# Moving a product from GpSimd to VectorE and LayerNorm's sums to ScalarE

## What was changed

The product du = delta * u leaves GpSimd's list and stands in VectorE's. VectorE's bn_stats and bn_aggr are dropped; ScalarE copies each half's rows in two pieces and takes the row sums along, and makes squared deviations with their row sums, from which mean and variance follow in small instructions. The last two units get tables of their own for the row work, the last half's gate transposes and output projection go to the dA banks, and its waits are set to match. All slots are set anew. The issue of the first weight load on ScalarE stands behind a wait for GpSimd's constants.

```diff
-DU_GP = (54, 55, 55, 62)
...
+DU_DVE = (53, 53, 58, 58)
...
-FIRST_DU_GP = (21, 36, 69, 69)
...
+FIRST_DU_DVE = (23, 29, 64, 73)
...
+V1_ACT = ((17, 17, 18), (21, 22, 26))
+V2_ACT = ((48, 53, 58), (77, 79, 82))
+
+END_O_PE = ((9, 12), (14, 14), (43, 44), (82, 82))
...
+END_F1_PE = ((23, 27, 29, 31), (43, 44, 48, 52), (61, 62, 65, 75), (105, 107, 110, 113))
...
-SHIFTS = (16, -33, -2)
...
-def due_rows(s, q, tasks, last=None):
+def due_rows(s, q, tasks, end):
 
     found = []
     for w in (s - 2, s - 1, s):
         for p in range(2) if 0 <= w < UNITS else ():
-            special = 2 * w + p - (2 * LAST - 1)
-            if last and w == LAST:
-                slots = last[p]
-            elif last is None and special >= 0:
-                slots = [at + SHIFTS[special] for at in tasks[0]]
+            if w < LAST - 1:
+                slots, at = tasks[p], QS * (s - 1 - w) + q
             else:
-                slots = tasks[p]
-            found += [(w, p, c) for c, at in enumerate(slots) if QS * (s - 1 - w) + q == at]
+                slots, at = end[2 * (w - LAST + 1) + p], QS * (s - LAST) + q
+            found += [(w, p, c) for c, slot in enumerate(slots) if slot == at]
     return found
...
-            return pa[:] if g == LAST and half and b else pb[:]
+            return dA[:, b, :] if g == LAST and half else pb[:]
+
+        def o_bank(w, p):
+
+            return dA[:, 2, :] if (w, p) == (LAST, 1) else pb[:]
...
-                    for v, c in due(s, q, DU_GP, first=FIRST_DU_GP):
-                        gp.wait_ge(s_delta, KT * v + c + 1)
-                        at = slot_of(v, c)
-                        nc.gpsimd.tensor_tensor(du[:, at, c % 2, :], delta[:, at, c % 2, :], u[:, at, c % 2, :],
-                                                ALU.mult).then_inc(s_du, 1)
...
-            def moments(mv, nm, rs, s_eps):
-
-                nc.scalar.activation(nm, mv[:, :, 0], ACT.Copy, scale=-1.0)
-                nc.scalar.activation(rs, mv[:, :, 1], ACT.Identity, bias=eps[:, 0:1]).then_inc(s_eps, 1)
+            def copy_rows(rows, bank, sums, s_e):
+
+                for t in range(2):
+                    nc.scalar.activation(rows[:, t, :], bank[:, t * DM:(t + 1) * DM], ACT.Copy,
+                                         accum_out=sums[:, t:t + 1]).then_inc(s_e, 1)
+
+            def deviations(rows, nm, rs, s_var):
+
+                for t in range(2):
+                    nc.scalar.activation(dev[:, t, :], rows[:, t, :], ACT.Square, bias=nm[:, t:t + 1],
+                                         accum_out=rs[:, t:t + 1]).then_inc(s_var, 1)
...
+            act.wait_ge(s_const, 4)
             act.dma_start(winT[:, :, 0:DI], winT_d.rearrange("(c p) n -> p c n", p=P)[:, :, 0:DI]).then_inc(s_win, 16)
...
-                        nc.scalar.activation(x1[:, p].rearrange("p t m -> p (t m)"), pb[:], ACT.Copy).then_inc(s_e1, 1)
...
+                        copy_rows(x1[:, p], o_bank(w, p), sum1[:, p], s_e1)
...
+                    for w, p, part in due_rows(s, q, V1_ACT, END_V1_ACT):
+                        m = 2 * w + p
+                        if part == 0:
+                            act.wait_ge(s_e1, 2 * m + 2)
+                            nc.scalar.activation(nm1[:, p], sum1[:, p], ACT.Copy,
+                                                 scale=-1.0 / DM).then_inc(s_mean1, 1)
+                        elif part == 1:
+                            act.wait_ge(s_mean1, m + 1)
+                            deviations(x1[:, p], nm1[:, p], rs1[:, p], s_var1)
+                        else:
+                            act.wait_ge(s_var1, 2 * m + 2)
+                            nc.scalar.activation(rs1[:, p], rs1[:, p], ACT.Identity, bias=eps[:, 0:1],
+                                                 scale=1.0 / DM).then_inc(s_eps1, 1)
...
+                    for v, c in due(s, q, DU_DVE, first=FIRST_DU_DVE):
+                        at = slot_of(v, c)
+                        dve.wait_ge(s_delta, KT * v + c + 1)
+                        nc.vector.tensor_tensor(du[:, at, c % 2, :], delta[:, at, c % 2, :], u[:, at, c % 2, :],
+                                                ALU.mult).then_inc(s_du, 1)
...
-                    for w, p, part in due_rows(s, q, R1_DVE, LAST_R1_DVE):
-                        m = 2 * w + p
-                        if part == 0:
-                            dve.wait_ge(s_e1, m + 1)
-                            row_stats(x1[:, p], stats1[:, p], s_st1)
-                        else:
-                            dve.wait_ge(s_st1, 2 * m + 2)
-                            row_moments(stats1[:, p], mv1[:, p], s_var1)
...
-                        if g == LAST and half and b:
-                            pe.wait_ge(s_hid, WT * (2 * g + 1))
-                        elif b:
-                            pe.wait_ge(s_gate, 2 * H + 1)
-                        elif g == 0:
-                            pe.wait_ge(s_u, KT)
-                            if half:
-                                pe.wait_ge(s_gate, 2)
-                        elif half == 0 or g == LAST:
-                            pe.wait_ge(s_e2, 2 * g + 1 if half else 2 * g - 1)
-                        else:
-                            pe.wait_ge(s_e2, 2 * g)
+
+                        if g < LAST or half == 0:
+                            if b:
+                                pe.wait_ge(s_gate, 2 * H + 1)
+                            elif g == 0:
+                                pe.wait_ge(s_u, KT)
+                                if half:
+                                    pe.wait_ge(s_gate, 2)
+                            else:
+                                pe.wait_ge(s_e2, 4 * g if half else 4 * g - 2)
...
+                        out = o_bank(w, p)
+                        if (w, p) != (LAST, 1):
+                            pe.wait_ge(s_gate, 4 * w + (2 if w == LAST else 4))
                         if p and w < LAST:
-                            pe.wait_ge(s_e1, 2 * w + 1)
+                            pe.wait_ge(s_e1, 4 * w + 2)
                         at = p * PW + t * P
                         for c in range(KT):
-                            mm(pb[:, t * DM:(t + 1) * DM], zg[:, c, at:at + P], woT[:, c, :], c == 0, False)
+                            if (w, p) == (LAST, 1) and c % 2 == 0:
+                                pe.wait_ge(s_gate, 4 * w + 3 + c // 2)
+                            mm(out[:, t * DM:(t + 1) * DM], zg[:, c, at:at + P], woT[:, c, :], c == 0, False)
                         for a in range(MT):
-                            last = nc.tensor.matmul(pb[:, t * DM + a * P:t * DM + (a + 1) * P],
...
                         elif p:
-                            pe.wait_ge(s_gate, 4 * UNITS)
+                            pe.wait_ge(s_hid, WT * (2 * w + 1))
...
+                        if (w, p) == (LAST, 1):
+                            pe.wait_ge(s_e2, 4 * w + 2)
```

More of the change, by code:

```diff
@@ L34 @@
 POOL_STATES = (0, 2, 4, 6, 8, 10, 12), (0, 2, 4, 6, 8, 10, 12)
[L38 to L42, removed]
-DU_GP = (54, 55, 55, 62)
-FIRST_X_PE, FIRST_X_ACT = (1, 7, 7, 15), (9, 9, 14, 16)
+X_PE, X_ACT = (0, 1, 7, 9), (3, 6, 13, 16)
@@ L45 @@
+CONV_PE, U_ACT = (1, 1, 2, 3, 11, 11, 14, 15), (10, 10, 20, 24)
+XD_PE, XD_ACT = (18, 19), 27
+DT_PE, DT_ACT = (31, 32, 35, 39), (36, 37, 38, 40, 40, 40, 43, 43, 45, 45, 47, 48)
+DT_DVE, LN_ACT, DELTA_DVE = (38, 39, 40, 41, 44, 47, 48, 49), (51, 51), (50, 50, 51, 51)
+DU_DVE = (53, 53, 58, 58)
+FIRST_X_PE, FIRST_X_ACT = (5, 6, 6, 7), (4, 4, 6, 9)
 FIRST_TAP_DVE = (0, 1, 2)
-FIRST_CONV_PE, FIRST_U_ACT = (15, 15), (12, 25, 28, 28)
-FIRST_DT_PE, FIRST_DT_ACT = (19, 22, 44, 47), (40, 42, 43, 43, 48, 52, 64, 64, 64, 64, 65, 65)
@@ L48 @@
-FIRST_DT_DVE, FIRST_LN_ACT, FIRST_DELTA_DVE = (8, 8, 10, 18, 62, 64, 65, 65), (52, 65), (23, 43, 65, 65)
-FIRST_DU_GP = (21, 36, 69, 69)
+FIRST_CONV_PE, FIRST_U_ACT = (9, 15), (11, 17, 23, 25)
+FIRST_DT_PE, FIRST_DT_ACT = (28, 39, 40, 58), (33, 34, 35, 33, 39, 50, 57, 58, 62, 58, 62, 64)
+FIRST_DT_DVE, FIRST_LN_ACT, FIRST_DELTA_DVE = (3, 3, 10, 16, 41, 48, 59, 61), (51, 64), (13, 17, 62, 66)
+FIRST_DU_DVE = (23, 29, 64, 73)
 XT_SP, ROWS_SP, XZ_SP = 20, 36, 40
-Z_PE, Z_ACT = (23, 23, 50, 55), (30, 30, 59, 63)
@@ L53 @@
[L53 to L67, removed]
-SHIFTS = (16, -33, -2)
+Z_PE, Z_ACT = (22, 22, 52, 54), (30, 30, 59, 59)
+LAST_Z_PE, LAST_Z_ACT = (1, 8, 18, 20), (20, 20, 28, 28)
+UD_ACT, OPEN_PE, EV_ACT = (-20, 8), 4, (40, 40)
+YT_PE, GATE_DVE = (35, 39), (41, 43)
+ACC_VE, ACC_POOL = 2, 5
@@ new lines @@
+O_PE, POW1_GP, N1_ACT = ((9, 9), (13, 13)), (21, 34), ((21, 23, 24), (34, 42, 43))
+T_PE, T_ACT = (19, 41), ((28, 28, 29), (45, 47, 48))
+F1_PE, F1_ACT = ((22, 27, 29, 31), (45, 46, 49, 52)), ((30, 31, 34, 36), (50, 51, 54, 56))
+F2_PE = ((32, 33, 33, 33), (54, 58, 61, 63))
+POW2_GP, N2_ACT, OUT_SP = (61, 91), ((70, 77, 94), (95, 112, 113)), (98, 121)
+E1_ACT, E2_ACT = (16, 21), (41, 65)
+V1_ACT = ((17, 17, 18), (21, 22, 26))
+V2_ACT = ((48, 53, 58), (77, 79, 82))
```

(108 more changed lines are left out.)

## What the kernel has to compute

```python
xz = x @ in_proj_w.T                       # 256 -> 2 * 512
xc, z = split(xz)
u = silu(causal_conv4(xc) + conv_b)
dt_low, B, C = split(u @ x_proj_w.T)       # 16, 16, 16
delta = softplus(dt_low @ dt_proj_w.T + 2 * dt_proj_b)
A = -exp(A_log)                            # 512 x 16
for l in range(1024):                      # for each of 512 channels and 16 states
    state = exp(delta[l] * A) * state + delta[l] * u[l] * B[l]
    y[l] = sum_over_states(state * C[l])
y = (y + u * D) * silu(z)
x1 = layernorm(x + y @ out_proj_w.T)       # (x - mean) / sqrt(var + 1e-5)
out = layernorm(x1 + relu(x1 @ w1 + b1) @ w2 + b2)   # 256 -> 1024 -> 256
```

## Where the time went without the edit

| what | before |
|---|---|
| median of three runs | 1020.75 us |
| the profiled execution | 1019.47 us, span 1017.3 us |
| GpSimd (POOL) busy | 920.4 us, 90%, 447 instructions |
| VectorE (DVE) busy | 898.7 us, 88%, 1298 |
| TensorE (PE) busy | 880.5 us, 87%, 4410 |
| ScalarE (ACT) busy | 816.1 us, 80%, 1490 |
| granted TensorE clock, mean | 0.949 |

### One profiled run, no edit

The page is one execution under the profiler, slowest core; times in us unless marked ns, Lnnn a source line. Parts: engine busy times, 40 slices in busy tenths (PEclk is TensorE's granted clock), DMA queues, the critical chain, the costliest instruction groups (busy, mean ns, idle before and its releaser), DMA issues. The chain is left out here.

```text
span 1017.3 us, 14513 instructions
## 1 busy us (share of the span) xinstructions
PE 880.5 (87%) x4410; PEld 638.5 (63%) x4410; DVE 898.7 (88%) x1298; ACT 816.1 (80%) x1490; POOL 920.4 (90%) x447
## 2 busy tenths in 40 slices
PE   7488659997999989997999979998899976979966
PEld 3155435675766766676766766667666854758855
DVE  3589999999998999989998999989998999999920
ACT  3878777889879988798878989798878898598833
POOL 2699999989999999999999999999999999999900
PEclk9599779999999999999999999999999998979998
DMA  6445434535454545455445444535453543222200
GB/s 222 127 137 182 165 135 153 183 132 162 155 166 167 169 135 174 149 167 164 158 139 183 155 139 165 186 131 183 128 181 128 170 154 100 68 80 67 60 21 21
DMA packets 87580, 143.96 MB, mean 142 GB/s; under 512 B 11088, under 2 KB 24912, under 8 KB 87504
## 3 DMA queue, kind: packets, MB, share of 16 engines
q1 hardware_dynamic: 87232, 142.53, 42.9%
q10 hardware_dynamic: 272, 0.52, 0.1%
HBM read 138.30 MB, written 4.72 MB: 141 GB/s over the span
## 5 line engine op out<-in xcount | busy, mean ns | idle before, releaser
L437 POOL TENSOR_TENSOR dbu<-du,bbc 128x1024 f32<-128x1024 f32 x224 | 526.9, 2380 | 0.1
L539 ACT ACTIVATE dA<-delta,A 128x512 f32<-128x512 f32 x448 | 301.6, 687 | 75.0 <-DVE gd L763 58.6
L450 POOL TENSOR_TENSOR gg<-h,cbc 128x1024 f32<-128x1024 f32 x112 | 266.4, 2378 | 3.6 <-DVE h L735 2.1
L735 DVE TENSOR_TENSOR_SCAN dA<-dA,dbu 128x512 f32<-128x512 f32 x144 | 169.6, 1212 | 16.5 <-POOL dbu L437 9.9
L838 PE MATMUL y<-ident,gd 128*128 128x128 f32 x1152 | 170.9, 278 | 15.4 <-DVE gd L763 12.8
L763 DVE TENSOR_TENSOR gd<-dA,cbc 128x512 f32<-128x512 f32 x252 | 165.1, 676 | 0.9 <-PE y L838 0.9
L838 PEld LDWEIGHTS y<-ident,gd 128*128 128x128 f32 x1152 | 135.7, 143 | 34.0 <-DVE gd L763 20.1
L735 DVE TENSOR_TENSOR_SCAN dA<-dA,state,dbu 128x512 f32<-128x512 f32 x108 | 133.8, 1272 | 9.3 <-ACT dA L539 6.6
L735 DVE TENSOR_TENSOR_SCAN h<-dA,dbu 128x512 f32<-128x512 f32 x112 | 132.3, 1206 | 8.3 <-ACT dA L539 8.0
L838 PEld LDWEIGHTS y<-ident,gg 128*128 128x128 f32 x896 | 106.8, 145 | 22.5 <-issue 18.8
L838 PE MATMUL y<-ident,gg 128*128 128x128 f32 x896 | 119.5, 278 | 0.7 <-POOL gg L450 0.7
(11 more groups left out here) (146 smaller groups left out, 1376.6 us busy)
## 6 DMA issues: line engine op xcount, KB each, us to landing
bbc<-bc_rows SPq DMA_DIRECT2D x224, 256.0 KB, 3.6
cbc<-bc_rows SPq DMA_DIRECT2D x224, 256.0 KB, 3.5
xT<-in_xT SPq DMA_DIRECT2D x8, 512.0 KB, 5.4
xz<-in_xT SPq DMA_DIRECT2D x8, 512.0 KB, 5.1
out<-y SPq DMA_DIRECT2D x16, 256.0 KB, 2.2
bbc<-bc_rows SPq DMA_DIRECT2D x32, 128.0 KB, 3.0
cbc<-bc_rows SPq DMA_DIRECT2D x32, 128.0 KB, 3.0
w<-in_w SPq DMA_DIRECT2D x2, 1024.0 KB, 7.8
```

The lines of the kernel that those rows point to most:

```text
L437: nc.gpsimd.tensor_tensor(dbu[:, t % DB_RING, :].rearrange("p (a l) -> p a l", a=2), du[:, slot_of(s, 2 * half)], bbc[:, t % B_RING, :].un ...
L450: nc.gpsimd.tensor_tensor(gg[:, j % GG_RING, :].rearrange("p (a l) -> p a l", a=parts), h[:, j % H_RING, :].rearrange("p (a l) -> p a l", ...
L539: nc.scalar.activation(dA[:, i % DA_RING, :], delta[:, slot_of(s, k), b, :], ACT.Exp, scale=A[:, k, n:n + 1]).then_inc(s_da, 1)
L735: nc.vector.tensor_tensor_scan(out, a0, d0, 0.0 if first else state[:, KT * n + k:KT * n + k + 1], ALU.mult, ALU.add).then_inc(s_scan, 1)
```

## Expected

The prediction took GpSimd to set the pace, in a ring with ScalarE and VectorE. About 27 us from the units and 4 us at the end made 31 us saved, for 990 us, range 975 to 1008.

## Measured

Run time went up by 1.5%.

The changed kernel takes 1037.22 us, the median of four runs (1035.52 to 1038.39), beside 1020.95 us for the kernel before in the same runs: ratio 1.0154, 95% interval 1.0128 to 1.0179. It is 16 us slower. The profiled execution took 1038.34 us, with a span of 1036.5 us.

A forecast was written before the change was run, and what follows sets the result against it.

The forecast's parts named there:

- A product on VectorE costs 673 ns: In the middle, each moved delta * u product was to cost what a 128x512 product costs on VectorE, 2.7 us a unit.
- VectorE gets about 1 us a unit lighter: In the middle, VectorE gains 2.7 us a unit of products and loses about 4 us of bn_stats and bn_aggr.
- GpSimd sets the pace, so 3 to 4 of the 5.1 us taken off it come through: In the middle, GpSimd, busy 108.45 of 110 us, loses 32 products; the gain over eight units was put at about 27 us.
- The prediction's 111 us for GpSimd after the change: In the middle, GpSimd's busy time a unit after the change, with ScalarE at 106 us staying below it.
- ScalarE gets 7 us a unit more: In the middle, 8 squares a unit at 591 ns and copies split in two take ScalarE from about 99 to 106 us.
- The feared outcome: In the middle, 32 LayerNorm groups each delay scans 1.8 us: 58 us against some 45 won, about 1034 us; slower 0.07.
- At the end 4 us are won: Between last products and last gate's transpose, new dA banks lift a wait; 4 of 11 us were counted as gained.
- the same ring: In the middle, ScalarE's exponentials and GpSimd's dbu feed VectorE's scans, whose results free both, leaving little slack anywhere.

## Review

### Why the prediction was wrong

It forecast 990 us, faster; the change made the kernel slower, 1037.22 us against 1020.95. **The main cause: delta * u on VectorE reads two SBUF tensors, and such a product and GpSimd's products hold each other up where they meet. With that product alone put back on GpSimd the changed kernel took 1012.25 us, 25.0 us less; with the product on VectorE, right behind delta, one operand moved from SBUF to PSUM took it from 1033.34 to 1018.15 us.** (That operand is the value before delta's last step, so the run serves for times alone.)

- **A product on VectorE costs 673 ns: this step failed.** It was priced by the gate's product of the same shape, which takes one operand from PSUM. The 32 products took 1413 ns each on average, 44.1 us in place of 21.5; 13 of them took 1.93 to 2.85 us, as each met a running product of GpSimd (dbu, or gg, the one with C) and finished some 0.55 us after it. Twelve of GpSimd's products were stretched in turn, from some 2.36 us to between 2.72 and 3.33. The row that set the price should have been one with the same operands' places, and VectorE's two-input instructions in the kernel before all had one in PSUM, so no row there gave it. The Trainium skill states that a VectorE instruction with two SBUF inputs contends with a GpSimd instruction that reads SBUF, and that one with at most one SBUF input, outside VectorE's 2-port modes, does not (SBUF — State Buffer, Who interferes with whom). The traces bear it out: all 32 products took 0.68 to 0.69 us once one operand was in PSUM.
- **VectorE gets about 1 us a unit lighter: failed with it.** It rose from 109.9 to 112.0 us busy a unit, since four products cost 5.1 us, where the 16 LayerNorm instructions that went had cost 3.0 (overlaps of instructions counted once). With the product held up by nothing it measured 109.3, 0.7 lighter than before.
- **GpSimd sets the pace, so 3 to 4 of the 5.1 us taken off it come through: nothing came through, as far as tried.** GpSimd was the fullest engine, at 114.2 of 116.4 us, with VectorE close behind at 109.9. With products of 0.68 us on VectorE, right behind delta, and GpSimd at 109.3 us busy, a unit took 116.4 us, as before; with the product on GpSimd, 115.7. So at those places the move gave nothing even without the hold-up: 1018.15 against 1012.25 us. Why is open: there the reuse of the PSUM bank waits for the product as well (ScalarE waited 12.2 us for it in all, and 2.4 for delta with the product on GpSimd), and what makes up VectorE's 6 to 7 us of waits a unit was not isolated. The prediction's 111 us for GpSimd after the change does not follow from its own rows either: 108.45 of 110 us scaled to a unit of 116 is 114.4, and 5.1 less is 109.3, which is what it measured without the hold-up; with it, 110.9.
- **ScalarE gets 7 us a unit more: too large.** It rose by 2.4 us (597.64 to 611.75 us over six units). A square took 0.50 us and its accumulator read 0.19, 0.69 together where 0.59 was assumed. Squares, copies, reads and small instructions added 5.0 us a unit (overlaps counted once), and 2.6 came off again, as with the new places it loaded tables 96 times and not 112, at 1.283 us each. The feared outcome, LayerNorm on ScalarE starving the scans, did not happen, though its 1034 us lies near the time measured: with the product back on GpSimd, ScalarE's new work stayed and the kernel was 8.6 us faster than before.
- **At the end 4 us are won: right in direction, a little small.** The last gate's transposes come 2.4 us after the last products and not 10.5, and the end is 5.8 us shorter (41.0 against 46.8 us). The new banks were not tried by themselves.
- **The start was left out of the sum.** With the new places ScalarE makes most of the second pair's softplus ahead of its first exp(delta * A), which starts at 42.67 us and not 36.77, and VectorE makes five steps of it, where it made one, ahead of the first scan, which starts at 46.7 and not 40.5 us. With the product on GpSimd, the first unit's old places took 4.7 us off, 1012.25 to 1007.57.

The medians add up: +25.0 for the product and +4.7 for the start, and for the rest (LayerNorm on ScalarE, the end, the other places) 1007.57 less 1020.95, -13.4, give +16.3. They come from runs at different times, in which the kernel before took 1020.83 to 1021.52 us, so each holds to about 0.7 us. Of the 25.0 us, 15.2 are the hold-up at the places behind delta, 5.9 what is left there without it (the product's work on VectorE and the waits for its bank, not separated), and 3.9 the changed kernel's own places, where 13 and not 9 products took over 1 us. What the -13.4 is made of was not tried, but the profiles show where it lies. With the product on GpSimd and the first unit's old places the span is 11.4 us shorter than before: 2.5 us in the first seven units, 3.4 in the last and 5.8 at the end, with a start 0.3 us later. So with the product left on GpSimd the middle gained 0.4 us a unit.

### What to carry to other kernels

Before a two-input product goes from GpSimd to VectorE, look where its operands lie: price it by a row with the same places as well as the same shape, and if both are in SBUF while GpSimd is busy there, count the wait for GpSimd's instruction to end, on both engines. An engine at 98% is not the only pace when the next one is at 94% and waits in the same ring: work moved from the first to the second gave nothing here. A new order of the work also moves the first instruction of the main loop; read its start as a term of its own.

### What the runs showed of the hardware that was not expected

A VectorE tensor_tensor of 128x512 in f32 with both inputs in SBUF took 0.66 to 0.69 us when GpSimd was idle or came after it, and up to 2.85 us when a 2.37 us product of GpSimd was running; the same with one input in PSUM took 0.676 to 0.692 us in all of 32 cases, in 20 of which a dbu or gg of GpSimd ran beside it. The hold-up is mutual: a gg that came 0.16 us after such a product took 2.73 us in place of 2.35. Who goes first is not fixed when a gg comes during the first of two such products: in the changed kernel it ran between the two in four places, and took 2.72 to 2.73 us, and behind both in three, and took 3.32 to 3.33. How many meet depends on the places: 13, 9 and 22 of 32 products were over 1 us in three kernels that differ in them and in what else VectorE does.

On ScalarE, each row sum costs an instruction of its own: 128 accumulator reads of about 0.19 us, 24.6 us in all, behind 64 squares and 64 copies.
